# Time mixing in a new order: the output added a step later, the weights ahead of the centring, the values summed ahead of the gated turn, the projections in two parts

## The chip, the cores and the metric

The kernel runs on one core of one Trainium2 chip. The metric is device time in microseconds (us), the median of several runs. TensorE (PE) multiplies matrices into PSUM, VectorE (DVE) and ScalarE (ACT) do the work on elements, GpSimd (POOL) and SyncE (SP) have no part in the stage that is changed. Engines wait for each other through semaphores only, and each works through its own queue in order. PEld in the rows is TensorE's loading of weights.

## What is computed

A two-layer network over 32 sequences of 64 positions and 256 features. Each layer has cross attention, a mixing of positions and a feed-forward part. The change is in the second layer's position mixing alone, which is applied to the normalised activations and added to them:

```python
def _L1_attn_ref(x, time_maa_k, time_maa_v, time_maa_r, time_maa_g, time_decay, time_faaaa, Wr, Wk, Wv, Wg, Wo, gamma, beta):
    xx = jnp.pad(x, ((0, 0), (1, 0), (0, 0)))[:, :T] - x
    xk = x + xx * time_maa_k          # and xv, xr, xg in the same way
    r = (xr @ Wr.T).reshape(B, T, Hh, Nn).transpose(0, 2, 1, 3)
    k = (xk @ Wk.T).reshape(B, T, Hh, Nn).transpose(0, 2, 3, 1)
    v = (xv @ Wv.T).reshape(B, T, Hh, Nn).transpose(0, 2, 1, 3)
    g = jax.nn.silu(xg @ Wg.T)
    ...
        att = rc @ kc * w_mat
        yc = att @ vc + rc @ state * wb
    ...
    mu = jnp.mean(y, axis=-1, keepdims=True)
    var = jnp.mean(jnp.square(y - mu), axis=-1, keepdims=True)
    yn = ((y - mu) / jnp.sqrt(var + EPS)).reshape(B, T, C) * gamma + beta
    return yn * g @ Wo.T
```

There are 32 heads of 8 features. The kernel takes a whole sequence as one block, so that the scan over a state falls away: `att` is the product of receive and key, times a table of decays, and `y` is `att` times the values.

## The kernel before, in words

The tokens are 16 tiles of 128 (two sequences each), kept in SBUF as `x` for the whole program. `l1_time_mixing` passes every tile through a chain that goes back and forth between three engines. Its parts, by their names in the code and the tiles in the rows:

- `normalise` (DVE, writes `tm_xn`), `turn_x` (PE, into `tm_turned`), a copy to `tm_xn_t` (ACT), `mix` (DVE, eight `tm_mixes` behind `tm_shift`);
- `project` (PE): receive and key into the bank `tm_made_t`, value and gate into the bank `tm_made`; ACT copies them to `r_apart`, `k_t`, `gate` (with Silu) and `v_apart`;
- `score_bands` (PE) makes four bands of scores, which rotate through three PSUM banks (`RING = 3`): bands 0 to 2 at the head of a step, the fourth later; `weigh` (DVE) multiplies each with the decays into `tm_att`;
- `sum_values` (PE, 64 small products into `tm_y`), a copy `y_t` (ACT), `turn_y` (PE) turns the result back;
- `centre` (DVE) makes the mean and the variance of each head, ACT takes the root (`head_root`), `scale_and_gate` (DVE) divides by it and applies gamma, beta and the gate;
- `turn_gated` (PE, into `tm_end`), a copy `gated_t` (ACT), `project_out` (PE, the other half of `tm_end`), and `add_tile` (DVE), which adds the result to `x` and gathers the moments (`tm_stats`).

The tiles are staggered: in one step an engine handles `ahead` (the newest tile), `front`, `back` and `done`, each one tile older. `staggered` runs the first and last steps written out, the middle ones in a loop of two steps. The order within a step is written by hand for each engine, in the three functions `step`. An engine that meets a wait holds all that stands behind it. DVE has `add_tile(done)` as the last work of its step, so the next tile's `normalise` stands behind the output projection of the oldest tile. PE turns the gated tile before it sums the values, and projects the output after that. Within DVE, `order` puts a wait behind an instruction whose result the next one reads. ACT loads its function table for Sqrt and for Silu once each in every step.

## Time and profile before

| What | us |
|---|---|
| Median of 3 runs (2754.80, 2754.88, 2764.57) | 2754.88 |
| The profiled execution's own time | 2760.74 |
| Its span, first to last instruction | 2759.0 |
| Time mixing in it, from 2365.7 to 2620.8 | 255.1 |

The mixing stage is 9% of the span. All else in the program is the same in both kernels. A row of the timeline reads: start, duration, engine, line, operation, output<-inputs, count, and in brackets the idle time of the engine before it and what ended that. Where several instructions are merged, the duration runs from the first start to the last end; the next row's start is then often earlier, as instructions of one engine overlap. A row of the stretches gives the busy time of each engine in the order PE, PEld, DVE, ACT, POOL, then PEclk, the clock that TensorE was granted as a share of 2.4 GHz (0.5 is 1.2 GHz), then DMA.

### The profile page before, as it was taken

The page shows a single profiled execution, that of the slowest core. Times are in us where ns is not written, and L with a number is a line of the kernel's source. Part 1 is how long each engine was busy: PE and PEld are TensorE (multiplying, and loading weights), DVE is VectorE, ACT ScalarE, POOL GpSimd, SP SyncE. Part 2 cuts the span into 40 slices and gives each one's busy share as a digit, 9 for nine tenths or more (in the row PEclk, how much of TensorE's full clock was granted, in tenths as well). Part 3 has the DMA queues.
Part 4 walks back from the last instruction along what each step waited for, and adds up shares of the span by engine and source line. Part 5 has one row for each costly group of instructions (what it writes and reads, how often), then busy time and mean ns, then how long its engine had stood idle before and what let it go on. Part 6 is the DMA issues. An engine that isn't in the chain of part 4 may idle for free. (4 is left out here: it accounts for less than half of the span.)

```text
span 2759.0 us, 50018 instructions
## 1 busy us (share of the span) xinstructions
PE 2392.2 (87%) x15465; PEld 1295.5 (47%) x15465; DVE 2143.8 (78%) x3911; ACT 1420.5 (51%) x2759; POOL 1551.7 (56%) x1094
## 2 busy tenths in 40 slices
PE   7999599999999999999987998499999588688754
PEld 4444122222223222222224666389898466466543
DVE  5888677777777777777757996678888788577677
ACT  2111265555555555555533343388888456345365
POOL 0766477777777777777745554177777655000022
PEclk9999699999999999999998887599999699888877
DMA  5000000000000000000000000287788211000000
GB/s 161 21 0 0 24 24 24 23 23 23 23 23 23 23 23 23 23 23 23 11 1 1 0 0 0 100 313 259 259 268 243 69 46 31 1 0 0 1 8 23
DMA packets 57255, 149.76 MB, mean 54 GB/s; under 512 B 14752, under 2 KB 31072, under 8 KB 50912
## 3 DMA queue, kind: packets, MB, share of 16 engines
q0 software_dynamic: 14352, 88.49, 9.9%
q1 hardware_dynamic: 42832, 60.42, 7.4%
q8 instruction: 34, 0.56, 0.1%
q14 instruction: 37, 0.30, 0.0%
HBM read 119.71 MB, written 16.52 MB: 49 GB/s over the span
## 5 line engine op out<-in xcount | busy, mean ns | idle before, releaser
L943 ACT ACTIVATE xa0a_probs<-xa0a_score 128x512 f32<-128x512 f32 (+1 forms) x832 | 456.0, 598 | 412.6 <-PE xa0a_score L1036 411.8
L790 DVE TENSOR_REDUCE xa0a_part_max<-xa0a_wide 128x1 f32<-128x400 f32 (+1 forms) x1024 | 517.2, 566 | 160.0 <-PE xa0a_wide L1014 159.8
L741 POOL TENSOR_TENSOR xa0a_pool_added<-xa0a_pool_added,xa0a_probs 128x1024 f32<-128x1024 f32 x224 | 553.9, 2473 | 45.9 <-ACT xa0a_probs L943 32.0
L1047 PE MATMUL xa0a_value<-xa0a_probs,xa0a_values 128*64 128x512 f32 (+1 forms) x1664 | 443.2, 617 | 0.0
L1034 PE MATMUL xa0a_score<-xa0a_q_twice,xa0a_k_parts 128*128 128x512 f16 (+1 forms) x832 | 321.8, 387 | 10.7 <-ACT xa0a_probs L943 9.5
L1036 PE MATMUL xa0a_score<-xa0a_q_shift,xa0a_k_ones 128*128 128x512 f16 (+1 forms) x832 | 316.7, 381 | 0.0
L1034 PEld LDWEIGHTS xa0a_score<-xa0a_q_twice,xa0a_k_parts 128*128 128x128 f16 (+1 forms) x832 | 81.5, 98 | 357.6 <-ACT xa0a_probs L943 296.7
L741 POOL TENSOR_TENSOR xa0a_pool_added<-xa0a_probs 128x1024 f32<-128x1024 f32 x32 | 75.3, 2352 | 266.4 <-ACT xa0a_probs L943 266.4
L1871 PE MATMUL moep_made<-moep_x_t,moep_in_hi 128*128 128x256 f16 x1316 | 198.9, 274 | 4.4 <-issue 2.8
L1734 POOL TENSOR_TENSOR moep_hidden_lo<-moep_hidden,moep_hidden_hi 128x256 f16<-128x256 f32 x141 | 139.1, 999 | 61.7 <-ACT moep_hidden_hi L1766 61.0
L1014 PE MATMUL xa0a_wide<-xa0a_k_parts,xa0a_q_twice 64*128 64x401 f16 (+1 forms) x512 | 142.7, 342 | 18.4 <-DVE xa0a_part_max L790 12.9
L806 DVE RECIPROCAL xa0a_sums<-xa0a_sums 128x128 f32<-128x128 f32 x128 | 108.8, 919 | 63.8 <-PE xa0a_sums L1057 63.8
L1047 PEld LDWEIGHTS xa0a_value<-xa0a_probs,xa0a_values 128*64 128x64 f32 (+1 forms) x1664 | 82.3, 135 | 140.7 <-ACT xa0a_probs L943 100.3
L233 POOL TENSOR_TENSOR ff_rstd<-ff_var_eps,keep_half_power 128x16 f32<-128x16 f32 x1 | 2.9, 2907 | 251.1 <-DVE ff_var_eps L241 251.1
L1014 PE MATMUL xa0a_wide<-xa0a_k_ones,xa0a_q_twice 64*128 64x400 f16 x512 | 142.7, 342 | 0.0
L545 ACT ACTIVATE xa_queries<-xa0m_folded 64x512 f32 x64 | 37.9, 592 | 199.4 <-PE xa0m_folded L570 199.0
L1871 PEld LDWEIGHTS moep_made<-moep_x_t,moep_in_hi 128*128 128x128 f16 x1316 | 127.1, 98 | 19.2 <-issue 3.1
L559 PE MATMUL xa0m_wide<-xa0q_x_hi,xa0q_w 128*96 (+1 forms) x512 | 132.6, 382 | 1.8 <-DVEq L506 1.8
L1798 DVE SCALAR_TENSOR_TENSOR moep_in_lo<-moe_raw,moep_in_hi 128x896 f16<-128x896 f32 x94 | 101.9, 1085 | 35.5 <-ACT moep_in_hi L1749 35.5
L1871 PE MATMUL moep_made<-moep_x_t,moep_in_lo 128*128 128x256 f16 x658 | 126.6, 274 | 0.3 <-DVE moep_in_lo L1798 0.3
L500 POOL TENSOR_TENSOR xa0m_rot<-xa0m_parts 96x512 f32<-96x512 f32 x64 | 81.2, 1268 | 72.7 <-DVE xa0m_parts L516 72.7
L1720 POOL DMA_INDIRECT moep_gathered<-token_rows,moe_token_list x94 | 90.5, 963 | 44.5 <-POOLq L71 22.4
(351 smaller groups left out, 5476.6 us busy)
## 6 DMA issues: line engine op xcount, KB each, us to landing
xa_kv<-in_ctx SPq DMA_DIRECT2D x32, 384.0 KB
lowered_rows<-moep_result SPq DMA_DIRECT2D x47, 256.0 KB, 3.2
xa0a_q_twice<-xa_queries SPq DMA_DIRECT2D x64, 128.0 KB, 2.3
xa0f_tall<-in_fold_tall SPq DMA_DIRECT2D x16, 384.0 KB, 3.1
xa0a_q_shift<-xa_queries SPq DMA_DIRECT2D x32, 128.0 KB, 2.2
keep_x<-in_x SPq DMA_DIRECT2D x4, 512.0 KB, 6.2
token_rows<-moer_rows SPq DMA_DIRECT2D x16, 128.0 KB, 1.7
keep_w_gating<-in_w_gating SPq DMA_DIRECT2D x1, 2048.0 KB, 15.5
```

What stands on the lines that cost most here:

```text
L559: last = nc.tensor.matmul(wide[h % 2][half][0:HALF, 0:SPAN], w1[:, w, c, h, half * HALF:(half + 1) * HALF], part[:, c, bass.ds(s * SPAN, S ...
L741: nc.gpsimd.tensor_tensor(pool_added[:], so_far[:], probs[(c + j) % SLOTS][:], ALU.add).then_inc(pool_adds, 1)
L790: nc.vector.tensor_reduce(part_max[:, i // 4, i % 4:i % 4 + 1], wide[(FILLS + i) % RING][:, 0:n], AX_X, ALU.max).then_inc(wide_read, 1)
L806: last = nc.vector.reciprocal(sums[:, cols], sums[:, cols])
L943: nc.scalar.activation(probs[slot][0:rows, half * HALF_Q:(half + 1) * HALF_Q], score[half][0:rows, :], ACT.Exp).then_inc(probs_ready, 1)
L1014: nc.tensor.matmul(wide[(FILLS + i + e) % RING][:, 0:hi - lo], q_twice[j][rows, i // 4 * P:(i // 4 + 1) * P], keys[j][rows, lo:hi], start= ...
L1034: nc.tensor.matmul(score[half][0:n, :], k_parts[j][:, c * P:c * P + n], q_twice[j][:, cols], start=True, stop=False)
L1036: nc.tensor.matmul(score[half][0:n, :], k_ones[j][:, c * P:c * P + n], q_shift[j][:, cols], start=False, stop=True).then_inc(scores_ready, 1)
L1047: last = nc.tensor.matmul(value[half * D_C:(half + 1) * D_C, :], values[j][0:n, c, :], probs[(c + j) % SLOTS][0:n, half * HALF_Q:(half + 1 ...
L1734: nc.gpsimd.tensor_tensor(hidden_lo[u][:, c, :], hidden[c][:], hidden_hi[u][:, c, :], ALU.subtract).then_inc(lo_ready, 1)
L1798: nc.vector.scalar_tensor_tensor(cut(in_lo[u]), cut(raw_in[r]), W_SCALE, cut(in_hi[u]), ALU.mult, ALU.subtract).then_inc(in_lo_ready, 1)
L1871: last = nc.tensor.matmul(made[c][:, part, :], w[u][:, k, 2 * c + part, :], x_t[u][:, half * CD + k, :], start=(n == 0), stop=(n == len(st ...
```

## The change

DVE's stagger becomes five deep: a tile's output is added one step later (`last`), between the weights of bands 0 to 2 and the fourth. All four weights come ahead of `centre`, and `scale_and_gate` follows `centre` directly. On PE, `project` is cut in two: `project_rk` keeps its place, `project_vg` comes behind the fourth band, and `sum_values` follows it; `turn_gated`, `turn_y` and `project_out` end the step. ACT's copies follow the same order, with Silu last. The turned `y` moves from the second half of the bank `y` to the second half of the bank `turned`, for which DVE waits for `xt_kept` ahead of `centre`. `project_out` waits in addition for the addition of the tile before (`tile_added`), since `result` exists once.

```diff
@@ -2359,12 +2359,12 @@
         k_made, r_made = map(chunks, parts(made_t))
         v_made, gate_made = parts(made)
         y_made_t = parts(y)[0].rearrange("p (c b n) -> p c b n", c=CD, n=SEQ)
-        y_flat, y_made = parts(y)[1], parts(y)[1].rearrange("p (h d) -> p h d", h=HEADS)
+        y_flat, y_made = parts(turned)[1], parts(turned)[1].rearrange("p (h d) -> p h d", h=HEADS)
         gated_turned_at, result = parts(end)
 
         cleared = sem("cleared")
         xn_ready, xt_ready, xt_kept, mixes_ready = sem("xn_ready"), sem("xt_ready"), sem("xt_kept"), sem("mixes_ready")
-        made_ready, rk_kept, vg_kept = sem("made_ready"), sem("rk_kept"), sem("vg_kept")
+        rk_made, vg_made, rk_kept, vg_kept = sem("rk_made"), sem("vg_made"), sem("rk_kept"), sem("vg_kept")
         scores_ready, att_ready = sem("scores_ready"), sem("att_ready")
         y_t_ready, y_t_kept, y_ready = sem("y_t_ready"), sem("y_t_kept"), sem("y_ready")
         head_var_ready, head_root_ready = sem("head_var_ready"), sem("head_root_ready")
@@ -2435,23 +2435,24 @@
                 dve.wait_ge(tile_added, t + 1)
                 moments.gather(dve, t)
 
-            def step(done, back, front, ahead):
+            def step(last, done, back, front, ahead):
                 if ahead:
                     deviations.normalise(xn[:], ahead[0]).then_inc(xn_ready, 1)
-                if done:
-                    centre(*done)
                 if back:
                     weigh(*back, range(RING))
-                if done:
-                    scale_and_gate(*done)
+                if last:
+                    add_tile(*last)
                 if back:
                     weigh(*back, range(RING, BANDS))
                 if ahead:
+                    dve.wait_ge(xt_kept, ahead[0] + 1)
+                if done:
+                    centre(*done)
+                    scale_and_gate(*done)
+                if ahead:
                     mix(*ahead)
-                if done:
-                    add_tile(*done)
-
-            staggered(dve, step, 4, order, 9 + 2 + 5)
+
+            staggered(dve, step, 5, order, 9 + 2 + 5)
             moments.finish(dve)
 
         @block.scalar
@@ -2464,33 +2465,34 @@
                 if ahead:
                     act.wait_ge(xt_ready, ahead[0] + 1)
                     nc.scalar.copy(xn_t[:].rearrange("p c b s -> p (c b s)"), xn_turned).then_inc(xt_kept, 1)
+                if front:
+                    t, u = front
+                    act.wait_ge(rk_made, t + 1)
+                    for i in range(STACK):
+                        nc.scalar.activation(r_apart[u][:, i, :, :], r_made, ACT.Copy, scale=band_rows[:, i:i + 1])
+                    nc.scalar.copy(k_t[u][:], k_made).then_inc(rk_kept, 1)
                 if done:
                     t, u = done
                     act.wait_ge(head_var_ready, t + 1)
                     nc.scalar.activation(head_root[u][:], head_var[u][:], ACT.Sqrt).then_inc(head_root_ready, 1)
                 if front:
                     t, u = front
-                    act.wait_ge(made_ready, t + 1)
-                    for i in range(STACK):
-                        nc.scalar.activation(r_apart[u][:, i, :, :], r_made, ACT.Copy, scale=band_rows[:, i:i + 1])
-                    nc.scalar.copy(k_t[u][:], k_made).then_inc(rk_kept, 1)
+                    act.wait_ge(vg_made, t + 1)
+                    for s in range(PAIR):
+                        rows = slice(s * SEQ, (s + 1) * SEQ)
+                        for i in range(STACK):
+                            at = s * PAD + i * D
+                            nc.scalar.copy(v_apart[u][rows, :, :].rearrange("p (g i) d -> p i g d", i=STACK)[:, i, :, at:at + D],
+                                           v_made[rows, :].rearrange("p (g i d) -> p i g d", i=STACK, d=D)[:, i, :, :])
+                if back:
+                    t, u = back
+                    act.wait_ge(y_t_ready, t + 1)
+                    nc.scalar.copy(y_t[:], y_made_t).then_inc(y_t_kept, 1)
                 if done:
                     act.wait_ge(gated_turned, done[0] + 1)
                     nc.scalar.copy(gated_t[:], chunks(gated_turned_at)).then_inc(gated_kept, 1)
                 if front:
-                    t, u = front
-                    nc.scalar.activation(gate[u][:], gate_made, ACT.Silu)
-                    for s in range(PAIR):
-                        rows = slice(s * SEQ, (s + 1) * SEQ)
-                        for i in range(STACK):
-                            at = s * PAD + i * D
-                            last = nc.scalar.copy(v_apart[u][rows, :, :].rearrange("p (g i) d -> p i g d", i=STACK)[:, i, :, at:at + D],
-                                                  v_made[rows, :].rearrange("p (g i d) -> p i g d", i=STACK, d=D)[:, i, :, :])
-                    last.then_inc(vg_kept, 1)
-                if back:
-                    t, u = back
-                    act.wait_ge(y_t_ready, t + 1)
-                    nc.scalar.copy(y_t[:], y_made_t).then_inc(y_t_kept, 1)
+                    nc.scalar.activation(gate[front[1]][:], gate_made, ACT.Silu).then_inc(vg_kept, 1)
 
             staggered(act, step, 4)
 
@@ -2502,19 +2504,22 @@
                     last = nc.tensor.transpose(xn_turned[:, c * P:(c + 1) * P], xn[:, c * P:(c + 1) * P], ident[:])
                 last.then_inc(xt_ready, 1)
 
-            def project(t, u):
+            def project_rk(t, u):
                 pe.wait_ge(mixes_ready, t + 1)
-                pe.wait_ge(vg_kept, t + 1)
                 for n, dst in ((RECEIVE, r_made), (KEY, k_made)):
                     for m in range(CD):
                         for c in range(CD):
-                            nc.tensor.matmul(dst[:, m, :], weights[n][:, c, m * P:(m + 1) * P], mixes[u][:, n, c, :],
-                                             start=(c == 0), stop=(c == CD - 1))
+                            last = nc.tensor.matmul(dst[:, m, :], weights[n][:, c, m * P:(m + 1) * P], mixes[u][:, n, c, :],
+                                                    start=(c == 0), stop=(c == CD - 1))
+                last.then_inc(rk_made, 1)
+
+            def project_vg(t, u):
+                pe.wait_ge(vg_kept, t + 1)
                 for n, dst in ((VALUE, v_made), (GATE, gate_made)):
                     for c in range(CD):
                         last = nc.tensor.matmul(dst, mixes[u][:, n, c, :], weights[n][:, c, :],
                                                 start=(c == 0), stop=(c == CD - 1))
-                last.then_inc(made_ready, 1)
+                last.then_inc(vg_made, 1)
 
             def score_bands(t, u, bands):
                 pe.wait_ge(rk_kept, t + 1)
@@ -2565,6 +2570,7 @@
 
             def project_out(t, u):
                 pe.wait_ge(gated_kept, t + 1)
+                pe.wait_ge(tile_added, t)
                 for c in range(CD):
                     last = nc.tensor.matmul(result, gated_t[:, c, :], weights[4][:, c, :], start=(c == 0),
                                             stop=(c == CD - 1))
@@ -2576,17 +2582,19 @@
                 if ahead:
                     turn_x(*ahead)
                 if front:
-                    project(*front)
+                    project_rk(*front)
                 if back:
                     score_bands(*back, range(RING, BANDS))
+                if front:
+                    project_vg(*front)
+                if back:
+                    sum_values(*back)
                 if done:
                     turn_gated(*done)
                 if back:
-                    sum_values(*back)
+                    turn_y(*back)
                 if done:
                     project_out(*done)
-                if back:
-                    turn_y(*back)
 
             staggered(pe, step, 4)
 def l1_feed_forward(nc, io, keep):
```

VectorE, one step in the middle of the loop, before; `tm_y` is the result of the values, `tm_head_root` the root that ACT makes, `tm_end` the projected output:

```order
L249 TENSOR_SCALAR tm_xn<-keep_x,keep_moments,tm_rstd 128x256
...
L2414 TENSOR_REDUCE tm_sums<-tm_y 128x32
...
L2418 TENSOR_SCALAR tm_head_var<-tm_sums 128x32
...
L2406 TENSOR_TENSOR tm_att<-tm_score,keep_decay 128x512
...
L216 RECIPROCAL tm_head_rstd<-tm_head_root 128x32
...
L2429 TENSOR_TENSOR tm_centred<-tm_centred,tm_gate 128x256
...
L2406 TENSOR_TENSOR tm_att<-tm_score,keep_decay 128x512
...
L2397 SCALAR_TENSOR_TENSOR tm_mixes<-tm_shift,keep_time_maa,tm_xn_t 128x128 x8
...
L2434 TENSOR_TENSOR keep_x<-keep_x,tm_end 128x256
```

VectorE, the same step now (the first weight stands for three):

```order
L249 TENSOR_SCALAR tm_xn<-keep_x,keep_moments,tm_rstd 128x256
...
L2406 TENSOR_TENSOR tm_att<-tm_score,keep_decay 128x512
...
L2434 TENSOR_TENSOR keep_x<-keep_x,tm_end 128x256
...
L2406 TENSOR_TENSOR tm_att<-tm_score,keep_decay 128x512
...
L2414 TENSOR_REDUCE tm_sums<-tm_turned 128x32
...
L2418 TENSOR_SCALAR tm_head_var<-tm_sums 128x32
...
L216 RECIPROCAL tm_head_rstd<-tm_head_root 128x32
...
L2429 TENSOR_TENSOR tm_centred<-tm_centred,tm_gate 128x256
...
L2397 SCALAR_TENSOR_TENSOR tm_mixes<-tm_shift,keep_time_maa,tm_xn_t 128x128 x8
```

The addition has moved from the end of the step to its middle, and nothing stands any more between the variance and the reciprocal that reads ACT's root.

TensorE, one step, before; a matmul of this list is two in the trace:

```order
L2528 MATMUL tm_score<-tm_r_apart,tm_k_t 64x256 x12
...
L2502 MATMUL tm_turned<-keep_ident,tm_xn 128x128 x2
...
L2511 MATMUL tm_made_t<-tm_mixes,keep_l_wr 128x128 x4
L2511 MATMUL tm_made_t<-tm_mixes,keep_l_wk 128x128 x4
L2515 MATMUL tm_made<-keep_l_wv,tm_mixes 128x256 x2
L2515 MATMUL tm_made<-keep_l_wg,tm_mixes 128x256 x2
...
L2528 MATMUL tm_score<-tm_r_apart,tm_k_t 64x256 x4
L2562 MATMUL tm_end<-keep_ident,tm_centred 128x128 x2
...
L2544 MATMUL tm_y<-tm_att,tm_v_apart 64x64 x32
L2569 MATMUL tm_end<-keep_l_wo,tm_gated_t 128x256 x2
L2555 MATMUL tm_y<-keep_turn_back,tm_y_t 64x64 x8
```

TensorE, the same step now:

```order
L2533 MATMUL tm_score<-tm_r_apart,tm_k_t 64x256 x12
...
L2504 MATMUL tm_turned<-keep_ident,tm_xn 128x128 x2
...
L2512 MATMUL tm_made_t<-tm_mixes,keep_l_wr 128x128 x4
L2512 MATMUL tm_made_t<-tm_mixes,keep_l_wk 128x128 x4
...
L2533 MATMUL tm_score<-tm_r_apart,tm_k_t 64x256 x4
L2520 MATMUL tm_made<-keep_l_wv,tm_mixes 128x256 x2
L2520 MATMUL tm_made<-keep_l_wg,tm_mixes 128x256 x2
...
L2549 MATMUL tm_y<-tm_att,tm_v_apart 64x64 x32
L2567 MATMUL tm_end<-keep_ident,tm_centred 128x128 x2
L2560 MATMUL tm_turned<-keep_turn_back,tm_y_t 64x64 x8
L2575 MATMUL tm_end<-keep_l_wo,tm_gated_t 128x256 x2
```

The fourth band has moved ahead of value and gate, the 64 value sums ahead of the gated turn, and the output projection to the end of the step, directly ahead of the next step's first bands.

## Rows read from the trace of the kernel before

**Rows 1.** Waits of VectorE, 2410.1 to 2569.84 us: total, times, longest
```profile
DVE keep_x L2434 <- PE tm_end L2569: 25.0, 11, 3.1
```

**Rows 2.** Stretches: one early step, the eleven steps, two of these
```profile
2397.41:2410.13 12.72, 10.84 (x168) 8.30 (x170) 10.92 (x33) 7.09 (x20) 0.00 (x0) 1.00 0.02 3
2410.13:2569.84 159.71, 132.26 (x1596) 103.44 (x1590) 120.44 (x353) 77.97 (x220) 0.00 (x0) 0.85 0.00 0
...
2424.39:2439.55 15.16, 12.83 (x150) 9.90 (x144) 10.92 (x32) 7.09 (x20) 0.00 (x0) 0.77 0.00 0
2454.17:2468.18 14.01, 11.33 (x149) 9.04 (x144) 10.92 (x33) 7.09 (x20) 0.00 (x0) 0.88 0.00 0
```

**Rows 3.** Timeline of VectorE over one step
```profile
2438.54 0.42 DVE L2434 TENSOR_TENSOR keep_x<-keep_x,tm_end 128x256 f32 x1 [3.07 <-PE tm_end L2569]
...
2439.55 0.40 DVE L249 TENSOR_SCALAR tm_xn<-keep_x,keep_moments,tm_rstd 128x256 f32 x1
2439.86 0.42 DVE L2414 TENSOR_REDUCE tm_sums<-tm_y 128x32 f32<-128x256 f32 x1
...
2442.11 1.89 DVE L2406 TENSOR_TENSOR tm_att<-tm_score,keep_decay 128x512 f32<-128x512 f32 x3 [0.24 <-DVE tm_head_var L2418]
2443.91 0.34 DVE L216 RECIPROCAL tm_head_rstd<-tm_head_root 128x32 f32<-128x32 f32 x1
...
2447.21 0.69 DVE L2406 TENSOR_TENSOR tm_att<-tm_score,keep_decay 128x512 f32<-128x512 f32 x1 [0.23 <-DVE tm_centred L2429]
2447.82 0.48 DVE L2392 TENSOR_TENSOR tm_shift<-tm_xn_t 128x126 f32<-128x126 f32 x2
...
2452.78 0.42 DVE L2434 TENSOR_TENSOR keep_x<-keep_x,tm_end 128x256 f32 x1 [2.18 <-PE tm_end L2569]
```

**Rows 4.** Timeline of TensorE: an early step, then two in the middle
```profile
2407.83 1.13 PE L2569 MATMUL tm_end<-keep_l_wo,tm_gated_t 128*128 128x256 f32 x4
...
2432.82 3.68 PE L2544 MATMUL tm_y<-tm_att,tm_v_apart 128*64 128x64 f32 x64 [0.17 <-DVE tm_att L2406]
2436.43 1.96 PE L2569 MATMUL tm_end<-keep_l_wo,tm_gated_t 128*128 128x256 f32 x4
2438.32 0.69 PE L2555 MATMUL tm_y<-keep_turn_back,tm_y_t 128*64 128x64 f32 x16
2438.93 1.11 PE L2528 MATMUL tm_score<-tm_r_apart,tm_k_t 32*64 32x256 f32 x24
2440.00 0.44 PE L2502 MATMUL tm_turned<-keep_ident,tm_xn 128*128 128x128 f32 x2
...
2442.07 1.03 PE L2515 MATMUL tm_made<-keep_l_wv,tm_mixes 128*128 128x256 f32 x4
...
2443.89 1.08 PE L2528 MATMUL tm_score<-tm_r_apart,tm_k_t 32*64 32x256 f32 x8
2447.09 0.44 PE L2562 MATMUL tm_end<-keep_ident,tm_centred 128*128 128x128 f32 x2 [2.12 <-DVEq L2430]
```

**Rows 5.** Timeline of ScalarE: the root's table load, the root, the gated copy
```profile
2440.87 1.28 ACT L2470 ACT_TABLE_LOAD   x1
2442.16 0.23 ACT L2470 ACTIVATE tm_head_root<-tm_head_var 128x32 f32<-128x32 f32 x1
...
2447.57 0.37 ACT L2479 COPY tm_gated_t<-tm_end 128x256 f32<-128x256 f32 x1 [1.74 <-PE tm_end L2562]
```

**Rows 6.** Timeline of VectorE in the last step: reciprocal behind the root
```profile
2613.36 0.35 DVE L216 RECIPROCAL tm_head_rstd<-tm_head_root 128x32 f32<-128x32 f32 x1 [0.35 <-ACT tm_head_root L2470]
```

**Rows 7.** Timelines of the first steps: ScalarE, TensorE, VectorE
```profile
2382.52 1.57 ACT L2475 ACTIVATE tm_r_apart<-tm_made_t,keep_band_rows 128x256 f32<-128x256 f32 x4 [4.31 <-PE tm_made L2515]
...
2387.16 2.05 PE L2511 MATMUL tm_made_t<-tm_mixes,keep_l_wr 128*128 128x128 f32 x8 [1.29 <-ACT tm_v_apart L2487]
...
2392.37 1.08 PE L2528 MATMUL tm_score<-tm_r_apart,tm_k_t 32*64 32x256 f32 x8
...
2393.50 0.69 DVE L2406 TENSOR_TENSOR tm_att<-tm_score,keep_decay 128x512 f32<-128x512 f32 x1 [6.05 <-PE tm_score L2528]
```

## The prediction

> **What bounds the kernel now.** The change touches only time mixing, so I read that stage. The stretches come first: the eleven steps from the fourth tile's normalise to the last one's take 159.71 us, 14.52 each, and DVE is busy for 120.44 of them [rows 2]. Next the waits: DVE waits in one place only, ahead of the addition, for the output projection, 25.0 us in 11 steps, 2.27 a step [rows 1]; its other gaps, of 0.23, are its own order waits [rows 3]. Then TensorE: it idles 2.12 us ahead of the gated turn [rows 4], because it waits for DVE's gating, and then puts the 64 value sums between that turn and the output projection. So a step is a ring: gating, turn, sums, projection, addition, next normalise and centring, gating. The reader is to see there that neither engine is full and that each waits once for the other.
>
> The granted clock decides what the ring costs. In all eleven steps TensorE fell to 1.2 GHz after that idle time. The mean clock is 0.88 in eight steps and 0.77 or 0.78 in three; one of each kind stands in the rows [rows 2]. 0.88 of 14.01 us is 3.4 us at the low level, 0.77 of 15.16 is 7.0. At the low level the value sums took 3.68 and the projection 1.96, against 1.13 at full clock [rows 4], a ratio of 1.73. The one step whose clock stayed at 1.00 took 12.72 [rows 2].
>
> **The change, part by part.** I follow a new step from G, the end of the gating, with durations from rows.
>
> *From G to the first weight.* DVE to PE 0.11: the gating ended at 2446.98, 0.23 ahead of the next weight [rows 3], and the turn began at 2447.09 [rows 4]. At full clock the turn ends after 0.44, ACT's copy takes 0.37 [rows 5] with two handovers of about 0.05 (as between PE and DVE at 2393.45 to 2393.50 [rows 7]), so the projection can start at 1.01. The turned-back values fill that gap: 0.28 until the next group can start behind two transposes (an estimate, 2 of the 8 + 8 + 2 matmuls that take 2.07 between 2440.00 and 2442.07, and a little more), then 0.61 (2438.32 to 2438.93) [rows 4]: 1.00. The projection takes 1.1, the 24 scores 1.07: 3.2. Meanwhile DVE mixes, which takes 2.78 (2447.82 to 2450.60, the end before the wait of 2.18), with 0.23 ahead and 0.15 behind it: normalise at 3.16 [rows 3].
> At the low level: the turn 0.5, the turn-back 0.61 x 1.73 = 1.06 (never seen there: 0.61 to 1.22, and I take the ratio of the projection), the projection 1.89 (2436.43 to 2438.32) [rows 4]: 3.56 with the 0.11. That is just as long as the low stretch of 3.4. The scores follow at full clock and end after 1.11, so the first weight starts at 4.72 with 0.05 of handover (2392.37 + 1.08 = 2393.45 to 2393.50) [rows 7]. DVE would have been there at 3.16 + 0.31 = 3.47: **a new wait of 1.25**.
>
> *From the first weight to G.* Three weights 1.80 (2442.11 to 2443.91), the addition with its moments 1.01 (2438.54 to 2439.55) [rows 3]: 7.53. The addition itself no longer waits: the projection has ended 2.9 us before. PE turns x and projects receive and key in 2.07, from 3.56 + 1.07 = 4.63 to 6.70; the fourth band ends 1.08 later, at 7.78 [rows 4]. The fourth weight starts at 7.83, **a second wait of 0.30**. It takes 0.61 (2447.21 to 2447.82), centring 2.01 (2439.86 to 2441.87), and 3.07 go from the reciprocal to the gating's end (2443.91 to 2446.98) [rows 3]. Before, the weights covered ACT's root. Now the reciprocal follows the variance at once and waits 0.35 for it [rows 6]. Sum: 7.83 + 0.61 + 2.01 + 0.35 + 3.07 = **13.87**. Crosswise: 14.52 - 2.27 (old wait) + 0.35 - 0.24 (the order wait that it replaces) + 1.25 + 0.30 = 13.91.
> If the low stretch begins before the turn, part of it falls into idle time and the step is shorter; at full clock throughout it would be: normalise 3.16, x turned 0.45 later (2439.55 to 2440.00), 2.07, 1.08, 0.05, then 6.04: 12.85. I take 13.8, close to the low end of the clock, since the rows show a fall in each of eleven steps. Saved: 0.72 x 11 = **7.9 us**.
>
> *The clock's cause stays.* New idle time of PE: after the fourth band come value and gate, 1.82 (2442.07 to 2443.89), and the sums, about 3.68 / 1.73 = 2.1. From the fourth band's end at 7.78 that makes 11.7, and the next turn starts at 13.98: 2.3 us idle, as against 2.12 before [rows 4]. What runs slowly then is turn, turn-back and projection instead of the sums, which were on the ring as well.
>
> *The pipeline's filling.* Before, ACT's copies for the first tile waited for value and gate too [rows 7]; now they start 1.7 earlier (1.82 less pipelining). The second projection no longer waits 1.29 for the copies of the values, nor do 1.82 of value and gate stand ahead of the fourth band. Together 4.8, and up to the whole 6.05 that DVE waited there [rows 7], since that projection ran partly at the low clock. The first full step took 12.72 at full clock, and I expect 13.8 there, so 1.1 is given back. Net 3.7 to 5; I take **4.2**, with 1 and 6.4 as bounds.
>
> *The end.* The last addition is now in a step of its own, but hangs on the same chain of turn, copy, projection. In the last three steps without mixing, the scores behind the projection hold the weights and with them the centring, which before went first; one such hold of 1.25 less what the addition's old wait gives back: I take a loss of **0.9**, 0 to 2.
>
> *At no cost.* The four-deep PE and ACT steps have as many instructions as before. By the schedule above, the wait for `tile_added` ahead of the projection is fulfilled some 8 us earlier, that for `xt_kept` some 3. Silu, now last on ACT, ends near G + 2.7 (turn and copy 1.0, table load 1.28, and as long as a copy), and value and gate need its buffer only near 7.7. If they had to wait, the sums would, and these have 2.3 us to spare. No DMA and nothing of POOL or SP moves.
>
> *A rule against the change.* The table load ahead of the root took 1.28 us and the root began 0.01 after it [rows 5]. The Trainium skill (ScalarE: Activation LUTs, What ACT_TABLE_LOAD costs) has about 1.38 us of drain in addition at each switch, 2.66 in all. The trace shows no such gap.
>
> Sum: 7.9 + 4.2 - 0.9 = 11.2. The profiled execution took 2760.74, so 2749.5 in its own terms; it lies 5.86 above the median of 2754.88, so **2743.7** in terms of the median.
>
> **Rivals.**
> *The clock stays up.* Idle time of 2.3 us may be so placed that TensorE doesn't fall. Step 12.85: 1.67 x 11 = 18.4, with 5 from the filling 23.4: **2731.5**. For it: the early step at 1.00. Against: eleven falls in eleven steps after a shorter idle time.
> *Two low stretches a step (slower).* If the low clock lasts 7.0 us as in the 0.77 steps, it covers the scores, the turn of x, receive and key as well, which then all lie on the ring. Another 3.4 us at the low level do about 1.8 of work, so 1.6 is added: 15.5 a step, 1.0 x 11 = 11 lost, 3.3 won at the ends: **2762**. It decides as soon as the long kind comes in about half of the steps (0.5 x 13.87 + 0.5 x 15.5 = 14.7). For it: three of eleven steps before were of this kind, and the work on the ring behind the idle time is longer now.
> *A mixture of both kinds:* in between, about 14.6 a step, **2752**.
> *The root comes late.* ACT copies receive and key (1.57 and about 0.4) behind the key projection, then loads the table: 6.70 + 0.2 + 2.0 + 1.28 = 10.2, and the variance is there at 10.45. With 1.38 of idle time behind the load, G would move by 1.1, the saving would be gone: **2756**. For it, only the page named above; against it, 0.01 us in the rows.
>
> **How the numbers follow.** Forecast 0.57, mixture 0.13, clock up 0.12, two low stretches 0.13, late root 0.05. The forecast alone has 2736 to 2751 (filling, end, 0.2 a step). Below 2741.1, 0.5% under the median, which is about what a measurement of this kernel can tell from no change, lie the risen clock and about a third of the forecast's own spread: 0.12 + 0.20 = 0.32. Above 2768.7 lies only a part of the two-stretch case: 0.03. The rest, 0.65, is within 0.5%. The range of 2733 to 2759 leaves out 0.08 below and 0.10 above.
>
> **What would show it.** Normalise to normalise 13.8; the addition with no wait; waits of about 1.25 ahead of the first weight and 0.3 ahead of the fourth, both for scores, and 0.35 ahead of the reciprocal; the low clock over turn, turn-back and projection; the value sums near 2.1 us. I am wrong if the mean clock of the steps lies near 1.00 or under 0.80, if the reciprocal waits over 1 us, or if the weights don't wait.

## The result and the profile after

The median fell from 2754.88 to **2740.54 us**, 14.3 us or 0.52%; the ratio, taken over all runs of both kernels, is 0.9932 (95% interval 0.9908 to 0.9955). It is further from 1 than the medians are, since two of the five runs took only 2732 and 2733 us. Measured again beside other kernels, the changed one had 2744.13 against 2757.92, a ratio of 0.9941 (0.9921 to 0.9960); one of its ten runs fell into a slow state (3157.24 us at a mean clock of 0.72), and the ratio leaves it out. I had predicted 2743.7, and had given the larger chance, 0.65, to a gain of under 0.5%; by the medians both measurements lie at that border, with 0.52% and 0.50%.

The profiled executions differ by more, 2730.5 against 2759.0 us of span, and about half of that isn't the change. The time before the first normalise of the stage was 13.6 us shorter in the changed kernel's profile, with the same instructions there; in the second profile of the changed kernel it was 2.9 us longer. So from here on I compare the stage itself, from its first normalise to the end of its last moments. Beside each other, in us:

| Part of the stage | before | after | after, again | predicted change | measured |
|---|---|---|---|---|---|
| filling, first to fifth normalise | 41.12 | 37.94 | 36.99 | -4.2 | -3.2, -4.1 |
| eleven steps | 159.71 | 150.03 | 152.09 | -7.9 | -9.7, -7.6 |
| the rest | 50.97 | 50.57 | 51.75 | +0.9 | -0.4, +0.8 |
| stage | 251.80 | 238.54 | 240.83 | -11.2 | -13.3, -11.0 |

The waits of VectorE in the eleven steps after (2393.36 to 2543.39 us): total, times, longest.

```profile
DVE tm_att L2406 <- PE tm_score L2533: 8.8, 17, 1.0
DVE tm_xn L249 <- DVE tm_mixes L2397: 6.6, 11, 0.8
DVE tm_head_rstd L216 <- ACT tm_head_root L2477: 3.9, 11, 0.4
```

The addition's 25.0 us [rows 1] are gone. In their place stand waits of the weights for scores, 0.8 a step, of the reciprocal for the root, 0.35 a step as in [rows 6], and one that I had hardly priced: normalise, 0.39 or 0.82 to 0.84 behind the mixing.

Stretches of five steps and of all eleven, with the columns of [rows 2]:

```profile
2393.36:2407.21 13.85, 11.51 (x169) 8.41 (x168) 11.09 (x33) 7.08 (x20) 0.00 (x0) 1.00 0.00 1
2407.21:2420.97 13.76, 11.04 (x127) 8.49 (x132) 11.08 (x32) 7.08 (x20) 0.00 (x0) 0.88 0.00 1
...
2461.54:2475.91 14.37, 11.61 (x170) 8.41 (x168) 11.08 (x32) 7.08 (x20) 0.00 (x0) 1.00 0.00 0
2475.91:2489.04 13.13, 10.32 (x144) 7.87 (x144) 11.00 (x32) 7.08 (x20) 0.00 (x0) 1.00 0.00 0
2489.04:2502.59 13.55, 10.81 (x126) 8.26 (x126) 11.00 (x32) 7.08 (x20) 0.00 (x0) 0.87 0.00 0
...
2393.36:2543.39 150.03, 122.02 (x1585) 92.11 (x1584) 121.59 (x352) 77.92 (x220) 0.00 (x0) 0.93 0.00 0
```

The mean clock is 1.00 in five of the eleven steps and 0.87 or 0.88 in six, where all eleven had fallen before. A step cut at its normalise mixes two passes of the ring (a low stretch at its end makes the next one late: 14.37 at 1.00), so the ring is better read from gating to gating. TensorE after, one pass at full clock and one at the low level, to set beside [rows 4]:

```profile
2403.98 0.44 PE L2567 MATMUL tm_end<-keep_ident,tm_centred 128*128 128x128 f32 x2 [2.26 <-DVEq L2430]
2404.35 0.69 PE L2560 MATMUL tm_turned<-keep_turn_back,tm_y_t 128*64 128x64 f32 x16
2404.96 1.13 PE L2575 MATMUL tm_end<-keep_l_wo,tm_gated_t 128*128 128x256 f32 x4
...
2407.68 0.44 PE L2504 MATMUL tm_turned<-keep_ident,tm_xn 128*128 128x128 f32 x2 [0.55 <-DVE tm_xn L249]
...
2412.76 2.09 PE L2549 MATMUL tm_y<-tm_att,tm_v_apart 128*64 128x64 f32 x64
2417.11 0.67 PE L2567 MATMUL tm_end<-keep_ident,tm_centred 128*128 128x128 f32 x2 [2.26 <-DVEq L2430]
2417.70 1.12 PE L2560 MATMUL tm_turned<-keep_turn_back,tm_y_t 128*64 128x64 f32 x16
2418.76 2.01 PE L2575 MATMUL tm_end<-keep_l_wo,tm_gated_t 128*128 128x256 f32 x4
```

VectorE in the same two passes, to set beside [rows 3]:

```profile
2403.44 0.42 DVE L2429 TENSOR_TENSOR tm_centred<-tm_centred,tm_gate 128x256 f32<-128x256 f32 x1
...
2407.21 0.41 DVE L249 TENSOR_SCALAR tm_xn<-keep_x,keep_moments,tm_rstd 128x256 f32 x1 [0.39 <-DVE tm_mixes L2397]
2407.54 1.88 DVE L2406 TENSOR_TENSOR tm_att<-tm_score,keep_decay 128x512 f32<-128x512 f32 x3
2409.33 0.41 DVE L2434 TENSOR_TENSOR keep_x<-keep_x,tm_end 128x256 f32 x1
...
2410.96 0.69 DVE L2406 TENSOR_TENSOR tm_att<-tm_score,keep_decay 128x512 f32<-128x512 f32 x1 [0.55 <-PE tm_score L2533]
...
2416.57 0.42 DVE L2429 TENSOR_TENSOR tm_centred<-tm_centred,tm_gate 128x256 f32<-128x256 f32 x1
...
2420.97 0.41 DVE L249 TENSOR_SCALAR tm_xn<-keep_x,keep_moments,tm_rstd 128x256 f32 x1 [0.84 <-DVE tm_mixes L2397]
2421.86 1.89 DVE L2406 TENSOR_TENSOR tm_att<-tm_score,keep_decay 128x512 f32<-128x512 f32 x3 [0.48 <-PE tm_score L2533]
...
2425.02 0.69 DVE L2406 TENSOR_TENSOR tm_att<-tm_score,keep_decay 128x512 f32<-128x512 f32 x1 [0.28 <-PE tm_score L2533]
...
2430.64 0.42 DVE L2429 TENSOR_TENSOR tm_centred<-tm_centred,tm_gate 128x256 f32<-128x256 f32 x1
```

Both gated turns come after the same idle time of 2.26 us; one ran at full clock (0.44), the other at the low level (0.67, and the projection 2.01 instead of 1.13). From the end of one gating to that of the next the first pass takes 13.13 us (2403.86 to 2416.99), the second 14.07 (2416.99 to 2431.06). Not all of these 0.94 are the clock's. The second pass also has the turn of VectorE's loop, behind which normalise comes 0.84 late instead of 0.39; the same two passes at full clock take 13.13 and 13.77 (the kernel with three products, below), so here the clock cost 0.30.

### The profile page after: what moved, and what is told of

Its sections match the earlier page's. It is cut to its first block and busy times, and to the rows that moved or that the text cites. A ratio compares the mean times of both kernels' runs of the same rounds, so it can differ in the third digit from the quotient of the medians.

```text
span 2730.5 us, 50028 instructions
## 1 busy us (share of the span) xinstructions
PE 2370.9 (87%) x15465; PEld 1272.5 (47%) x15465; DVE 2140.3 (78%) x3911; ACT 1419.2 (52%) x2759; POOL 1554.3 (57%) x1094
```

## The experiments

My theory was a **ring** through three engines: gating, turn, projection, scores, weights, and beside it mixing, normalise, x turned, receive and key, fourth band, fourth weight, then centring and gating again. Each part of the change moves one link, so one part alone should bring little and one part undone should cost much. The first rival: the later addition takes the old wait away and the rest hardly matters. The second question was the clock, the third what bounds the step that is left. All times in one table; the ratio is to the kernel before on the same chip.

| Kernel | stage | a step (of eleven) | clock there | ratio (95% interval) |
|---|---|---|---|---|
| before | 251.8 | 14.52 | 0.85 | 1 |
| changed | 238.5 | 13.64 | 0.93 | 0.9932 (0.9908 to 0.9955) |
| changed, again | 240.8 | 13.83 | 0.92 | 0.9941 (0.9921 to 0.9960) |
| before, later addition alone | 252.5 | 14.40 | 0.85 | 0.9996 (0.9980 to 1.0011) |
| addition in its own step | 252.7 | 15.10 | 0.89 | 0.9996 (0.9977 to 1.0015) |
| projections in one | 286.6 | 17.04 | 0.80 | 1.0112 (1.0055 to 1.0168) |
| gated turn ahead of the sums | 289.2 | 17.03 | 0.80 | 1.0138 (1.0106 to 1.0170) |
| weights behind the centring | 276.1 | 16.46 | 0.90 | 1.0113 (1.0083 to 1.0143) |
| the same, old bank for y | 285.0 | 17.02 | 0.80 | 1.0130 (1.0103 to 1.0156) |
| six useless products | 235.3 | 13.46 | 1.00 | 0.9939 (0.9918 to 0.9960) |
| three useless products | 231.8 | 13.34 | 1.00 | 0.9929 (0.9899 to 0.9959) |
| fourth weight in between | 224.2 | 12.77 | 1.00 | 0.9903 (0.9883 to 0.9922) |
| the same, again | 224.5 | 12.77 | 1.00 | 0.9892 (0.9844 to 0.9940) |
| and steps written out | 218.1 | 12.31 | 1.00 | 0.9882 (0.9838 to 0.9927) |

### One part alone: the later addition in the kernel before

```diff
-            def step(done, back, front, ahead):
+            def step(last, done, back, front, ahead):
                 if ahead:
...
                     weigh(*back, range(RING))
+                if last:
+                    add_tile(*last)
                 if done:
                     scale_and_gate(*done)
...
                     mix(*ahead)
-                if done:
-                    add_tile(*done)
...
                 pe.wait_ge(gated_kept, t + 1)
+                pe.wait_ge(tile_added, t)
```

> The kernel before with one part of the change alone: the output is added a step later, everything else as before. Theory B (the later output takes the wait of 2.27 us a step away): a step of 12.5 to 13 instead of 14.52, the stage 230 to 236 instead of 251.8 us. Theory A (the sums and the turned values are still on the ring): the addition no longer waits, but the centring waits about 2 us for the turned values instead, a step of 14.2 to 14.8, the stage 248 to 254.

No gain that can be told: 252.5 us of stage against 251.8. Waits of VectorE in its eleven steps:

```profile
DVE tm_sums L2414 <- PE tm_y L2555: 18.3, 11, 2.5
DVE tm_xn L249 <- DVE tm_mixes L2397: 6.6, 11, 0.8
```

The addition waits no longer, but the centring now waits for the values that are turned back, 1.7 us a step: TensorE still does sums, projection and turn-back one after the other (sums 3.42 us in one of these steps, mostly at the low level). The first rival falls: the wait went to the next link.

### The addition back in its own step

```diff
-            def step(last, done, back, front, ahead):
+            def step(done, back, front, ahead):
...
-                    weigh(*back, range(RING))
-                if last:
-                    add_tile(*last)
-                if back:
-                    weigh(*back, range(RING, BANDS))
+                    weigh(*back, range(BANDS))
...
                     mix(*ahead)
+                if done:
+                    add_tile(*done)
```

> The changed kernel with one part undone: the output is added at the end of the same step again. Theory A (one ring through three engines; every part of the change takes work off it): the addition waits for turn, copy and projection again, about 2 us a step, so a step takes about 14.4 instead of 13.64 us and the stage (first normalise to last moments) 250 to 254 instead of 238.5 us. Theory B (only the later output matters): the same, since this is the part that took the old wait away. Both: the wait ahead of the addition is back, 1.5 us or more each step.

The size came (252.7, 15.10 a step), the place didn't: the addition waited for the projection 2.8 us in 3 of the eleven steps, not in each. Waits of VectorE there, then two fourth weights in its timeline:

```profile
DVE tm_att L2406 <- PE tm_score L2531: 25.3, 11, 3.5
...
DVE keep_x L2434 <- PE tm_end L2573: 2.8, 3, 1.0
```

```profile
2434.21 0.69 DVE L2406 TENSOR_TENSOR tm_att<-tm_score,keep_decay 128x512 f32<-128x512 f32 x1 [1.54 <-PE tm_score L2531]
...
2450.20 0.69 DVE L2406 TENSOR_TENSOR tm_att<-tm_score,keep_decay 128x512 f32<-128x512 f32 x1 [3.14 <-PE tm_score L2531]
```

The addition and its moments stand ahead of normalise again, 1.0 us, so x is turned later, receive, key and the fourth band follow later, and the fourth weight waits 1.5 us, or 3.1 where TensorE fell to the low clock behind its second idle time of the pass, 1.79 us ahead of x's turn, so that receive and key ran slowly (1.56 and 1.91 instead of 1.06 each). So it is the branch over x that closes the ring.

### The projections in one, and the gated turn ahead of the sums

```diff
                     project_rk(*front)
+                    project_vg(*front)
                 if back:
                     score_bands(*back, range(RING, BANDS))
-                if front:
-                    project_vg(*front)
```

> The changed kernel with value and gate projected directly behind receive and key again, ahead of the fourth score band. Theory A: the fourth weight, on which the centring now hangs, waits 1.8 us longer for its scores in each step; a step takes 15.3 to 15.6 us, the stage 262 to 272, slower than the kernel before. Theory B: the stage stays at 237 to 241 us.

```diff
-                if back:
-                    sum_values(*back)
                 if done:
                     turn_gated(*done)
                 if back:
+                    sum_values(*back)
+                if back:
                     turn_y(*back)
```

> The changed kernel with the gated tile turned ahead of the 64 value sums again. Theory A: the sums (2.1 to 3.7 us) stand on the ring between gating and the next scores; a step takes 16 to 17 us, the stage 275 to 287. Theory B: the stage stays at 237 to 241 us.

Both cost some 50 us. The second came out just over what I had put at most (289.2 against 287, 17.03 a step against 17), the first 1.4 to 1.7 a step over it. VectorE's waits for scores in the eleven steps, of the one and of the other:

```profile
DVE tm_att L2406 <- PE tm_score L2533: 45.7, 22, 2.3
```

```profile
DVE tm_att L2406 <- PE tm_score L2533: 45.6, 22, 4.1
```

4.2 us a step in both. With the projections in one, TensorE runs dry for 3.32 us ahead of the gated turn, and the low clock then reaches further: the 24 scores behind the projection took 2.00 us, not 1.11. I had counted the later fourth band (1.8) and not the longer low stretch. In the other kernel the idle time is 4.28 and the sums between turn and projection take 3.68.

### The weights behind the centring

```diff
                     deviations.normalise(xn[:], ahead[0]).then_inc(xn_ready, 1)
+                    dve.wait_ge(xt_kept, ahead[0] + 1)
+                if done:
+                    centre(*done)
                 if back:
                     weigh(*back, range(RING))
                 if last:
                     add_tile(*last)
-                if back:
-                    weigh(*back, range(RING, BANDS))
-                if ahead:
-                    dve.wait_ge(xt_kept, ahead[0] + 1)
                 if done:
-                    centre(*done)
                     scale_and_gate(*done)
+                if back:
+                    weigh(*back, range(RING, BANDS))
```

> The changed kernel with the centring ahead of the weights of bands 0 to 2, and the fourth weight behind the gating, as before; the output is still added a step later. Theory A: the centring waits for nothing new, but the sums wait for a fourth weight that comes behind the gating, and turned values and projection follow them, so the sums are on the ring again: a step of 16.5 to 17.5 us, the stage 275 to 284. Theory B: the stage stays at 237 to 241 us.

The other one has the same order without the wait for `xt_kept`, since `y` is back in its bank:

```diff
-        y_flat, y_made = parts(turned)[1], parts(turned)[1].rearrange("p (h d) -> p h d", h=HEADS)
+        y_flat, y_made = parts(y)[1], parts(y)[1].rearrange("p (h d) -> p h d", h=HEADS)
```

> As the run with the weights behind the centring, but with the turned values in their old bank, so that the centring doesn't wait for the copy of x, a wait of some 4 us a step that the earlier run had brought in. Theory A (sums behind a fourth weight that comes after the gating are on the ring): a step of 15 to 16.5 us, the stage 255 to 275. If the wait for the copy was all that made the earlier run slow: 13.6 to 14.5 us a step, the stage 238 to 250.

The first of the two said little: the centring waited 41.0 us in 11 for ACT's copy of the turned x, a wait that comes with the new bank for y. The second was slower still, 17.02 a step, outside what I expected. Its VectorE waits, and its ScalarE around the root:

```profile
DVE tm_head_rstd L216 <- ACT tm_head_root L2476: 27.6, 11, 2.5
DVE tm_sums L2414 <- PE tm_y L2559: 18.6, 11, 1.9
```

```profile
2459.33 0.39 ACT L2472 COPY tm_k_t<-tm_made_t 128x256 f32<-128x256 f32 x1
2459.74 1.28 ACT L2476 ACT_TABLE_LOAD   x1
2461.03 0.23 ACT L2476 ACTIVATE tm_head_root<-tm_head_var 128x32 f32<-128x32 f32 x1
```

The variance was there at 2455.66, but ScalarE does the root behind the copies of receive and key, so the reciprocal waits 2.5. Order on VectorE and order on ScalarE belong together: this kernel doesn't price the weights' place alone, and what that place alone is worth stays open.

### The clock: useless products in the idle time

```diff
+                if back and done:
+                    pe.wait_ge(y_t_kept, back[0] + 1)
+                    for i in range(6):
+                        nc.tensor.matmul(parts(y)[1], weights[4][:, 0, 0:P], weights[4][:, 0, :], start=True, stop=True)
                 if done:
                     turn_gated(*done)
```

> The changed kernel with six useless products put on TensorE in every step, in its idle time ahead of the gated turn, into a half bank that nobody reads. If the granted clock after that idle time costs time (five of eleven steps of the changed kernel had a low stretch over turn, turn-back and projection, and these took some 14.0 from gating to gating against 13.1), then the mean clock rises to 1.00 in all steps, a step takes 13.1 to 13.4 and the stage 230 to 235 us, although TensorE does more. If the clock is without effect on the ring, the stage stays at 237 to 241, or grows by what the products hold up.

> As the changed kernel, with three useless products of 256 columns on TensorE ahead of the gated turn (six ran longer than the idle time). They take about 1.4 us (half of the 2.86 that six took), so they fit into 2.26 us of idle time and delay nothing. If the granted clock is the only thing that still differs from step to step: mean clock 1.00 in all eleven steps, a step of 13.1, a stage of 230 to 233 (238.5 as it is). If the shorter activity doesn't hold the clock: several steps at 0.87 or 0.88 remain, a step of 13.4 to 13.7, a stage of 234 to 239. If the waits for the scores at the head of the step were caused by the low clock alone, they go; if by the ring, 0.4 a step is left.

> The changed kernel itself, a second execution with a profile, to see what is the kernel's and what one execution's. If the stage's time is the kernel's: 236 to 241 us, a step of 13.5 to 13.8. If the steps at full clock are chance: their number is other than six of eleven, and with 0.94 us a low step, five more or fewer make 5 us.

(Two of these expectations miscount the changed kernel's steps; the rows above have six low and five at full clock. And the 0.94 that one of them takes for a low step holds the loop's turn too.) Six products overran: the gated turn began 1.03 us after the gating's end, not 0.11. Three fit. TensorE with three, then two stretches of steps and all eleven:

```profile
2442.33 1.56 PE L2595 MATMUL tm_y<-keep_l_wo 128*128 128x256 f32 x6 [0.47 <-ACT tm_y_t L2490]
2444.12 0.44 PE L2567 MATMUL tm_end<-keep_ident,tm_centred 128*128 128x128 f32 x2 [0.22 <-DVEq L2430]
```

```profile
2434.22:2447.35 13.13, 11.88 (x150) 8.92 (x150) 11.00 (x33) 7.09 (x20) 0.00 (x0) 1.00 0.00 0
2447.35:2460.91 13.56, 11.88 (x150) 8.92 (x150) 11.00 (x33) 7.09 (x20) 0.00 (x0) 1.00 0.00 0
...
2407.32:2554.05 146.73, 130.72 (x1650) 98.14 (x1650) 121.06 (x352) 78.02 (x220) 0.00 (x0) 1.00 0.00 0
```

The clock stayed at 1.00 in all eleven steps, and the stage fell to 231.8, 6.8 under the changed kernel's: 3.3 in the eleven steps, which is 0.55 for each of the six slow passes in the mean, and 3.5 behind them. The steps now alternate between 13.12 and 13.55 (one has 13.77), not 13.1 throughout. The waits at the head of the step are gone, the fourth weight still waits 0.55 in each (6.0 in 11): that one belongs to the ring. The whole time of this kernel can't be told from the changed one's; the stage can. The repeated kernel had four steps at full clock and seven low, and 240.8. Its eleven steps are 5.4 longer than with the three products, 0.67 for each of eight slow passes (the first of these lies ahead of the first step). The fall came at another place there in some passes: turn and turn-back at full clock, then projection and scores (2.00) slow.

```profile
2419.61 0.44 PE L2567 MATMUL tm_end<-keep_ident,tm_centred 128*128 128x128 f32 x2 [2.26 <-DVEq L2430]
...
2420.60 1.82 PE L2575 MATMUL tm_end<-keep_l_wo,tm_gated_t 128*128 128x256 f32 x4
```

### What bounds the step that is left: the fourth weight between centring and scaling

```diff
                 if done:
                     centre(*done)
+                if back:
+                    weigh(*back, range(RING, BANDS))
+                if done:
                     scale_and_gate(*done)
```

(with the same weight taken out ahead of the centring.)

> The changed kernel with the fourth weight moved between the centring and the scaling. The centring then no longer stands behind the fourth band's scores (0.28 to 0.55 us of waiting a step) and the weight covers ScalarE's root (0.35 us). Theory A (the ring): a step takes 12.4 to 12.9 instead of 13.64 us, both waits are gone, the stage takes 222 to 229 instead of 238.5 us, and the kernel beats both. Rival C (the scores behind the projection hold the step, whatever stands behind them): the wait ahead of the first weight grows by what is saved, a step stays at 13.5 or more.

> The version with the fourth weight between the centring and the scaling, again, beside the changed kernel on one chip. If its gain is the ring's: a stage of 222 to 226, 12 to 17 us under the changed kernel's in the same call, and a median some 8 to 16 us lower. If it came from the other chip: no difference above 3 us in the stage.

VectorE of this kernel, four lines of one step:

```profile
2448.45 0.18 DVE L2418 TENSOR_SCALAR tm_head_var<-tm_sums 128x32 f32<-128x32 f32 x1
2448.86 0.69 DVE L2406 TENSOR_TENSOR tm_att<-tm_score,keep_decay 128x512 f32<-128x512 f32 x1 [0.23 <-DVE tm_head_var L2418]
2449.66 0.35 DVE L216 RECIPROCAL tm_head_rstd<-tm_head_root 128x32 f32<-128x32 f32 x1
...
2456.51 0.41 DVE L249 TENSOR_SCALAR tm_xn<-keep_x,keep_moments,tm_rstd 128x256 f32 x1 [0.82 <-DVE tm_mixes L2397]
```

The centring gives the fourth band the time that it lacked, and the weight covers the root: neither waits for another engine any more. TensorE's idle time ahead of the gated turn shrank to 1.17, and the clock never fell. The stage is 224.2 and 224.5, 14 to 16 under the changed kernel's; run together on one chip, the two have medians of 2730.73 and 2744.13. Of this gain 6.8 us are as much as the three products gave by the clock alone, and against that kernel a step is 0.57 shorter still. That is the two waits, 0.55 and 0.35, less what VectorE's own order puts in their place, 0.23 ahead of the weight and 0.11 ahead of the reciprocal. VectorE now waits for nothing but its own order, and the longest of that is normalise's 0.39 and 0.82.

### The loop's turn

```diff
-            staggered(dve, step, 5, order, 9 + 2 + 5)
+            for newest in range(TILES + 4):
+                step(*((t, t % 2) if 0 <= t < TILES else None for t in range(newest - 4, newest + 1)))
```

(The diff is against the version just above.)

> The version with the fourth weight between centring and scaling, with VectorE's sixteen steps written out in place of a loop of two. There nothing but its own order holds VectorE: normalise comes 0.38 us behind the mixing within a turn of the loop and 0.82 at its turn, where the prediction had put 0.15. If these are the loop's turn and the addresses taken from its counter: normalise 0.15 behind the mixing everywhere, a step of 12.3 in place of 12.77, a stage of 218 to 221 (224.3). If normalise needs the 0.38 anyway (its address or its operands), only every second step gains 0.43: 12.55, a stage of 221 to 223. If the longer code has a price of its own, each step waits more elsewhere: 12.8 or above, a stage of 224 or above.

VectorE and a stretch of this kernel:

```profile
2442.55 2.19 DVE L2397 SCALAR_TENSOR_TENSOR tm_mixes<-tm_shift,keep_time_maa,tm_xn_t 128x128 f32<-128x128 f32 x8
2444.89 0.41 DVE L249 TENSOR_SCALAR tm_xn<-keep_x,keep_moments,tm_rstd 128x256 f32<-128x256 f32 x1 [0.15 <-DVE tm_mixes L2397]
```

```profile
2432.58:2444.90 12.32, 10.40 (x150) 7.86 (x144) 11.00 (x33) 7.08 (x20) 0.00 (x0) 1.00 0.00 1
```

Normalise comes 0.15 behind the mixing in every step, the step is 12.31 and the stage 218.1, as the first theory had it. The 0.46 a step are normalise's: its wait shrank by 0.45 in the mean, two other order waits by 0.09 each, and the reciprocal waits 0.28 for the root again, 0.17 more than before. The stage is the shortest of all, 33.7 us under the kernel before; the median is 2720.11 us, and the ratio of 0.9882 (0.9838 to 0.9927) can't be told from that of the version above.

## Why the prediction was right in sum and wrong in steps

**The ring, right.** The addition's wait is gone, the reciprocal waits 0.35, the sums take 2.09 (2.1 predicted), TensorE idles 2.26 ahead of the gated turn (2.3), and the branch over x ends in a wait ahead of the fourth weight. Undoing one part cost 14 to 51 us of stage (the weights' place not cleanly priced), and the later addition alone brought nothing, so that part is worth something only with the others; no other part was tried alone. For the stage -11.2 was predicted, -13.3 and -11.0 were measured.

**The clock's fall in every step, wrong.** It fell in six and in seven of eleven. The idle time was there as predicted; I had read from the eleven falls before that it decides alone, and it doesn't; what else does, no run here shows. The longer low stretches of the rivals didn't come: in both profiles of the changed kernel no step's mean clock lies under 0.85. The rival of a clock that stays up held for the other steps; with three products it stayed up in all, and the stage was then 20.0 under the kernel before's, where that rival had 23.4.

**The step at full clock, 12.85, mis-sized.** It measured 13.13 and 13.55 in turn, 13.34 in the mean. The term that failed is "0.15 behind" the mixing for normalise: 0.39 within a turn of the loop, 0.82 or more at its turn, 0.45 too little in the mean. The 0.15 is true of the first steps, which are written out; the first step of the loop already had 0.52. VectorE before, one of each kind:

```profile
2376.64 0.41 DVE L249 TENSOR_SCALAR tm_xn<-keep_x,keep_moments,tm_rstd 128x256 f32<-128x256 f32 x1 [0.15 <-DVE tm_mixes L2397]
...
2397.41 0.41 DVE L249 TENSOR_SCALAR tm_xn<-keep_x,keep_moments,tm_rstd 128x256 f32 x1 [0.52 <-DVE tm_mixes L2397]
```

In the eleven steps before, normalise stood behind the addition and its moments and idled 0.34 at most, 1.5 us in 5 steps; the prediction counted only order waits of 0.23 there. As soon as the addition moved away the 6.6 us in 11 stood there, with the later addition alone too, and with the addition's wait gone they lie on the ring. The written-out steps show it: with 0.15 the step is 0.46 shorter.

**The price of the low clock, 1.02, mis-sized.** (13.87 less 12.85.) It was 0.55 a slow pass in the one profile, 0.67 in the other. The slow turn, turn-back and projection are partly covered by the normalise that is late anyway. Pass by pass from gating to gating, against the same pass with three products, the low clock cost 0.30 to 0.54 where normalise stands at the loop's turn, and 0.73 to 0.97 where it doesn't; four of six slow passes of the one profile stood there, four of eight of the other. In the low pass above, at the turn, the weights wait 0.48 and 0.28, together 0.76, where I had 1.25 and 0.30; ahead of the first weights it was 0.48 to 1.15 in all slow passes, and nothing in the others. The errors cancel: a slow pass took 13.95 to 14.10, against 13.87, and the steps at full clock, which I had not expected, brought the mean to 13.64 and 13.83. That the sum for the eleven steps came out so near is luck in this part: each kind of step took longer than I had put, and fewer steps ran low.

**Filling and end.** 4.2 predicted, 3.2 and 4.1 measured; the third step gave back 5.9 (16.22 to 10.36), inside the 4.8 to 6.05 of the working, but the fourth gave away 2.5 (12.72 to 15.25), where I had 1.1. VectorE after in that fourth step, and TensorE ahead of its scores:

```profile
2380.71 1.89 DVE L2406 TENSOR_TENSOR tm_att<-tm_score,keep_decay 128x512 f32<-128x512 f32 x3 [2.18 <-PE tm_score L2533]
2383.86 0.69 DVE L2406 TENSOR_TENSOR tm_att<-tm_score,keep_decay 128x512 f32<-128x512 f32 x1 [1.27 <-PE tm_score L2533]
```

```profile
2376.37 2.08 PE L2549 MATMUL tm_y<-tm_att,tm_v_apart 128*64 128x64 f32 x64
```

3.45 of waits for scores, more than in any of the eleven steps. The rows say why: VectorE came to normalise at 2378.11, so early that TensorE was still at the sums and the turn-back of the tile before, and the scores behind them ended at 2380.65. No run here takes this step apart. For the end I had put a loss of 0.9; it was a gain of 0.4 in one profile and a loss of 0.8 in the other, and the clock accounts for more than that: with the three products the end was 3.5 shorter.

**The late root, 0.05, didn't come.** In the changed kernel the root began 0.09 us after the variance (2413.56 to 2413.65), 0.59 behind the end of its table load, and the reciprocal waited the 0.35 that I had put. The idle time of 1.38 that this rival had behind the load would have held it longer. The kernel with the old bank for y shows the root 0.01 us behind its table load while VectorE waits for it. The Trainium skill (ScalarE: Activation LUTs, What ACT_TABLE_LOAD costs) has a drain of about 1.38 us at each switch; the trace disagrees for this load, and the measurement decides.

## What to carry to other kernels

When several engines close a ring, look for the branch that ends last, not for the longest wait: taken away alone, the addition's wait reappeared here at the next link. Ask of every wait that goes what it had covered, the loop's own turn included, and price that from a place where no wait hides it. Where a result comes a little late, put independent work of the waiting engine ahead of the wait: the fourth weight between centring and scaling removed waits of 0.55 and 0.35 us a step for 0.34 of order waits.

## What the runs showed of the hardware

- After the same 2.26 us of idle time TensorE's gated turn ran at full clock in some steps and at 1.2 GHz in others, in both profiles of one kernel; in the second it also fell behind the turn, at the projection (1.82 us instead of 1.13). In the kernel with the addition in its own step the turn behind 2.27 us ran at full clock, and receive and key behind the next 1.79 us at the low one. With 1.17 and 1.34 us of idle time there (the last two versions) it fell in none of eleven steps, and with the idle time mostly filled by products of no use in none either.
- A loop of two steps on VectorE costs more than its instructions show: 0.39 us between the mixing and the next normalise, 0.82 to 0.84 at the loop's turn, and 0.15 where the steps are written out; over eleven steps 5 us where VectorE bounds the step.
